# One-hot comparisons one group at a time, gathers released by TensorE's progress, and alternating TensorE groups in the two SAGE layers of a graph kernel

**Profile.** The page is one execution under the profiler, slowest core; times in us unless marked ns, Lnnn a source line. Parts: engine busy times, 40 slices in busy tenths (PEclk is TensorE's granted clock), DMA queues, the critical chain, the costliest instruction groups (busy, mean ns, idle before and its releaser), DMA issues.

```text
span 7776.7 us, 195149 instructions
## 1 busy us (share of the span) xinstructions
PE 5466.2 (70%) x50548; PEld 3980.7 (51%) x50549; DVE 4877.0 (63%) x14801; ACT 3047.8 (39%) x7424; POOL 5059.1 (65%) x4726
## 2 busy tenths in 40 slices
PE   3677777777774647777777777435788884888887
PEld 3565656565652236666666666323444442444444
DVE  7556565555556557777777777575666663555565
ACT  2111111111112125555555555413555552666665
POOL 1776767676760137777777777026777774777777
PEclk9656565755655765555555555568999997999999
DMA  4223232323223433233333333034555553444444
GB/s 123 57 56 77 56 77 56 78 56 77 56 67 123 134 70 54 54 54 54 54 54 54 54 54 53 18 95 99 124 124 124 125 124 93 118 119 115 117 121 111
DMA packets 600101, 647.29 MB, mean 83 GB/s; under 512 B 331120, under 2 KB 490354, under 8 KB 599664
## 3 DMA queue, kind: packets, MB, share of 16 engines
q0 software_dynamic: 190000, 384.58, 24.5%
q1 hardware_dynamic: 338379, 238.04, 10.6%
q10 hardware_dynamic: 71640, 23.81, 1.2%
HBM read 562.39 MB, written 83.23 MB: 83 GB/s over the span
## 4 chain that ended last, share of the span: by engine, by line
DVE 27%; POOL 20%; issue 18%; DMA 16%; PE 7%; DVEq 6%; SPq 3%; ACT 1%; POOLq 1%; ACTq 0%
POOL rows L652 14%; DMA acc<-list_dst 10%; POOL acc L672 6%; DMA acc<-y_d 2%; DVE acc L1940 2%; DVE acc L1754 2%; DVEq L632 1%; DVE den L1937 1%; DVE acc L1806 1%; DMA acc<-in_x 1%; DMA acc<-t_part,acc 1%; DVE acc L1753 1%; PE psa L1427 1%; PE psa L1687 1%; DVE acc L1803 1%
## 5 line engine op out<-in xcount | busy, mean ns | idle before, releaser
L652 POOL DMA_INDIRECT rows<-t_gat,idx x3168 | 3082.0, 973 | 1143.0 <-issue 965.4
L672 POOL DMA_INDIRECT acc<-t_part,acc x1400 | 1821.8, 1301 | 546.1 <-issue 457.2
L1427 PE MATMUL psa<-rhs,rows 128*128 128x176 f32 (+1 forms) x6336 | 1757.5, 439 | 335.7 <-DVEq L1959 278.6
L1427 PEld LDWEIGHTS psa<-rhs,rows 128*128 128x128 f32 x6336 | 1533.7, 318 | 478.6 <-DVEq L1959 316.5
L1232 ACT ACTIVATE acc<-psa 128x384 bf16<-128x384 f32 x3200 | 1290.0, 508 | 885.2 <-PE psa L1506 735.8
L1133 ACT ACTIVATE oht<-psc 22x1024 bf16<-22x1024 bf16 x408 | 412.9, 1012 | 1475.8 <-PE psc L1383 1383.6
L1506 PE MATMUL psa<-den,rhs 125*32 125x384 bf16 x12800 | 787.8, 341 | 198.1 <-ACT acc L1232 154.0
L1413 PE MATMUL psc<-oh,wgt 128*8 128x22 f32 (+1 forms) x6336 | 288.9, 205 | 524.6 <-ACT wgt L1144 520.7
L1086 ACT ACTIVATE acc<-stg,acc 128x128 bf16<-128x128 f32 x1818 | 553.1, 387 | 197.9 <-issue 114.8
L1506 PEld LDWEIGHTS psa<-den,rhs 125*32 125x32 bf16 x12800 | 286.3, 96 | 651.8 <-ACT acc L1232 424.5
L1413 PEld LDWEIGHTS psc<-oh,wgt 128*8 128x8 f32 (+1 forms) x6336 | 232.9, 94 | 637.0 <-ACT wgt L1144 625.6
(11 more groups left out here) (348 smaller groups left out, 8165.4 us busy)
## 6 DMA issues: line engine op xcount, KB each, us to landing
rows<-list_src SPq DMA_DIRECT2D x200, 500.0 KB
rows<-t_gat,idx POOLq DMA_INDIRECT x3168
acc<-y_d SPq DMA_DIRECT2D x50, 1000.0 KB, 5.3
y_d<-stg SPq DMA_DIRECT2D x100, 250.0 KB, 2.8
acc<-t_part,acc POOLq DMA_INDIRECT x1400
acc<-t_sage SPq DMA_DIRECT2D x300, 62.5 KB
adw<-win_d SPq DMA_DIRECT2D x820, 2.2 KB
adw<-win_d SPq DMA_DIRECT2D x788, 0.4 KB
```

Of the source, the lines that this page charges most:

```text
L652: eng.indirect_dma_start(rows[:, j, 0:spec["width"]], None, spec["table"], bass.IndirectOffsetOnAxis(ap=idx[:, j:j + 1], axis=0)).then_inc ...
L672: eng.indirect_dma_start(h_prow[u][:, t, :], None, t_parts[layer], bass.IndirectOffsetOnAxis(ap=h_idx[u][:, t:t + 1], axis=0)).then_inc(h_ ...
L1427: last = eng.matmul(sums(half, q, h), rows[:, slot * TH + j, 0:D], right, start=(j == 2 * q), stop=(j == 2 * q + 1))
```

**Old kernel.**

- median of 3 runs: 7770.23 us (7768.27 to 7772.47)
- the profiled execution, its own time: 7778.59 us
- its span: 7776.7 us
- busy over the span: TensorE / VectorE / ScalarE / GpSimd: 5466.2 (70%) / 4877.0 (63%) / 3047.8 (39%) / 5059.1 (65%) us
- stretch 6600 to 7700 us, inside the second SAGE layer: TensorE / VectorE / ScalarE / GpSimd busy: 908.95 / 650.03 / 677.17 / 838.38 of 1100 us
- mean granted clock of TensorE in that stretch: 0.95

**Task.**

```python
def _sage_conv(x, src, dst, Wl, Wr, b):
    n = x.shape[0]
    msg = x[src]
    agg = jax.ops.segment_sum(msg, dst, num_segments=n)
    cnt = jax.ops.segment_sum(jnp.ones((src.shape[0],), x.dtype), dst, num_segments=n)
    agg = agg / jnp.maximum(cnt, 1.0)[:, None]
    return agg @ Wl.T + x @ Wr.T + b

h = _sage_conv(x, src, dst, Wl0, Wr0, b0)
h = jax.nn.relu(_bn_eval(h, g0, be0, rm0, rv0))
h = _sage_conv(h, src, dst, Wl1, Wr1, b1)
return _bn_eval(h, g1, be1, rm1, rv1)
# and around it: x = _layernorm(x + that)
```

**Patch.** On VectorE the one comparison of 128 x 2875 elements that makes a tile's target one-hots becomes 23 comparisons of 128 x 125 elements, each against one column of the target list; the last one alone is waited for. On GpSimd the second to seventh gather of a tile each wait until TensorE has done two more of that tile's fetch groups (2, 4, ... 12). On TensorE the segment products of one tile and the fetch groups of the next alternate one by one instead of in blocks of four; the transposes still follow the fetch group 7 and the weight products fetch group 11.

```diff
@@ gathers on GpSimd
                 for t in range(TP):
+                    if t:
+                        eng.wait_ge(hyb["gps"], (e + n0) * GP + (k * GP + 2 * t))
+                        eng.sem_inc(alone, 1)
                     eng.indirect_dma_start(h_prow[u][:, t, :], None, t_parts[layer],
@@ step on TensorE
             def step(e, t):
-                for first in range(0, GP, 4):
-                    for g in range(first, first + 4) if there(e, t - 1) else ():
+                for g in range(GP):
+                    if there(e, t - 1):
                         segment(e, t - 1, g)
-                    for g in range(first, first + 4) if there(e, t) else ():
+                    if there(e, t):
                         gather(e, t, g)
-                    if there(e, t - 2) and first == 4:
+                    if there(e, t - 2) and g == 7:
                         turn(e, t - 2)
-                    if there(e, t - 2) and first == 8:
+                    if there(e, t - 2) and g == 11:
                         products(e, t - 2)
                 for g in range(GP, GT) if there(e, t - 1) else ():
                     segment(e, t - 1, g)
@@ targets on VectorE
-                link(tt(oh_dst[u], iota1[:, 0:NP_].unsqueeze(1).to_broadcast([EP, GT, NP_]),
-                        h_dstm[:, 0:GT].unsqueeze(2).to_broadcast([EP, GT, NP_]), ALU.is_equal))
+                for g in range(GT):
+                    last = eng.tensor_scalar(oh_dst[u][:, g, :], iota1[:, 0:NP_], h_dstm[:, g:g + 1], None, ALU.is_equal)
+                link(last)
                 eng.sem_inc(hyb["ohd"], 1)
```

**After the run.** The edit hardly moved the run time (+0.26%).

| | median us | |
|---|---|---|
| before | 7770.02 | 7748.81 to 7796.38 |
| after | 7791.45 | 7760.58 to 7813.4 |
| ratio | 1.0026 | 95% interval 1.0019 to 1.0033 |

The account below looks back on a forecast made before the run. GpSimd was taken to bound a step at about 11.8 us, with list loads close behind at 10.8 us; a step of 11.1 us saves 0.7 us x 200 = 140 us, giving 7630 us, range 7450 to 7800 us.

Parts of the forecast that it names:

- The gain of 140 us: Whole kernel: a step of the two SAGE layers falls to 11.1 us, 0.7 us x 200 = 140 us less.
- The alternation was put at nothing: TensorE: one-by-one order feeds ScalarE's evictions more evenly; put at nothing, TensorE's own work being nearly continuous either way.
- Its rival for a slower kernel: TensorE: each switch between fetch group and segment product costs 0.03 us, 32 a step, 1 us; about 7900 us; slower 0.23.
- GpSimd was taken as the bound, 11.8 us a step: GpSimd, SAGE steps: seven gathers, 9.1 us of work and 2.7 us of gaps, about 11.8 us, hardly ever waiting.
- The stall of the gathers goes: GpSimd gets in between 23 short comparisons, breaking up a stall of 7 x (1.299 - 0.95) = 2.4 us per step.
- The comparisons should be no dearer: VectorE: 23 short comparisons should cost no more than the one of 3.16 us, as they need not wait for each other.
- its own sum of 3.5 us: VectorE: 23 comparisons at the 0.154 us of the smallest one, end to end, would take 3.5 us.
- The list loads hold the step at about 10.8 us: VectorE's source comparison: loads land 7.13 to 9.16 us after issue, 3.7 us to next issue; step not far below 10.8 us.
- The pacing was put at nothing: GpSimd's paced gathers spread the same traffic and were not expected to shorten the landing of the list loads.

**Why the prediction was wrong.**

Two steps of the prediction failed. The gain of 140 us rested on GpSimd as the engine that sets the step, and it does not: with the 23 comparisons alone a gather fell to 0.975 us and the kernel took 7764.81 us, 1.0002 of before. What held the step there were the list loads, with 55.8% of the chain of waits in the kernel before, and a loop of VectorE and TensorE. And the new order on TensorE was put at nothing, but it costs.

The main cause of the slower kernel is this order, by way of TensorE's switch between products of 32 columns (the fetch groups, four side by side) and products of 125 columns (the segments). Put back into blocks of four, with the other two parts kept, the kernel ran at 0.9992 of before; as changed it runs at 1.0026, and with the alternation alone at 1.0084. A pair of segment product and fetch group takes 0.58 us one by one and 0.38 us in blocks of four. With the fetch group as one product of 128 columns, so that nothing switches, the pair takes 0.33 us. Eight pairs in two blocks of four have four switches, one by one they have 16; in a step that is 8 switches against 32. A switch costs 0.09 us in blocks and 0.12 us on average one by one, which makes 3.2 us more for TensorE in a step. Its own work becomes 11.72 us, and no step inside a layer can be shorter. Before, steps were 11.48 us long in the median and 11.63 on average, of which TensorE needed about 11.72 - 3.2 = 8.5 us, so most of the 3.2 us went into time in which it had waited. Some 20 us in all were left by the medians of the runs; in the two profiled executions, which lie 41 us apart, the average step went from 11.63 to 11.92 us. The Trainium skill says in TensorEngine Tiling (Array Packing), Key Properties, that "Changing tiling mode (not just tile) drains the TensorE"; the 0.17 us in which no weights are loaded at every change of shape in the kernel after, and the 0.33 us pair without one, agree with it.

Taking only the switch away did not make the changed kernel faster: it ran at 1.0136. VectorE's 23 comparisons then had 24% of the chain of waits, TensorE waited 2.0 us a step for VectorE, and its granted clock fell to 0.83 and 0.86. The switch shows by itself once one comparison of 1.73 us stands in their place: 1.0021 with it and 0.9882 without.

Point by point:

- **The alternation was put at nothing.** This step failed, and it is the one that made the kernel slower. The prediction said that TensorE's work is nearly continuous either way, and took the order as free; TensorE in fact had about 3 us of a step to spare, and the order used them up. Its rival for a slower kernel had the right mechanism, a price per switch, but took 0.03 us for each of 32, with no row behind it; measured are 0.12 us. Its time of about 7900 us was too high all the same, as it laid the cost on top of a step that other engines hold, where it mostly filled TensorE's waiting.
- **GpSimd was taken as the bound, 11.8 us a step.** This step failed too, and the forecast gain went with it. GpSimd hardly waited because it was given work as early as it could take it, and not because the others waited for it. With the 23 comparisons alone it had 2.3 us a step less to do, its wait for TensorE rose from 43.2 to 340.0 us in a stretch of 1800 us, and the time was the same (1.0002).
- **The stall of the gathers goes.** Right: a gather fell from 1.299 to 0.982 us. The reason given, that GpSimd gets in between short comparisons, is not needed: with a single comparison of 1.73 us that reads one tensor, and no gap in it, a gather took 0.963 us. The old comparison read two tensors. But the number of tensors does not decide alone: beside the source comparison, which reads one tensor and does 2048 elements in 0.78 us, gathers took up to 1.47 us. The Trainium skill says in SBUF — State Buffer, SBUF: two separate sides, that VectorE and GpSimd share a port pair, which one of them holds for a whole instruction: VectorE in a two-port mode, or with two SBUF inputs against a GpSimd operation that reads SBUF. A gather of 3.24 us beside the two-input comparison and none over 1.02 us beside the one of 1.73 us agree; which mode a comparison ran in no run here shows.
- **The comparisons should be no dearer.** Wrong: its own sum of 3.5 us was already above the 3.16 us of the one comparison, and the 23 take 3.96 us, 0.17 us each. They lie in a loop that the prediction missed: VectorE finishes a tile, combines the sums of the next, makes the one-hots and adds the transposed sums, and only then TensorE's weight products can run, for which VectorE waits. With the 23 comparisons and blocks of four TensorE waited there 1.6 us a step, before 0.7 us; with the 23 comparisons alone they had 26% of the chain of waits, the one comparison had 4%. With one comparison of 1.73 us in their place and blocks of four, the time was 0.9899 of before. How much of that 1% is the shorter loop and how much the gathers without stalls was not separated.
- **The list loads hold the step at about 10.8 us.** Right that they are a second bound, too low in its size: the sum took the shorter of its two landings, 7.13 us, and with the other, 9.16 us, it gives 12.9. With both others out of the way they had 55.1% of the chain, and the median step was 11.21 us.
- **The pacing was put at nothing.** Right: without it the changed kernel ran at 1.0021, with it at 1.0026, intervals overlapping.

That the 7791.45 us lie inside the stated range of 7450 to 7800 us is no merit of the sum: the gain that it was built on did not come, and the cost that it left out did.

**What to carry to other kernels.**

An engine whose queue never runs empty need not be the bound: ask what would be shorter if it were faster, and look for the loop through the other engines' program order. Before interleaving products of different tile shapes on TensorE, count the switches and price one from a place in the trace where the shape changes; here 24 more a step made 3.2 us more for TensorE, and the kernel slower. GpSimd's gathers can run at full speed beside one long comparison on VectorE, as they did beside the one-input form of 1.73 us, but look at each form in the trace. That form compared all groups with one column and so does not make the one-hots that the kernel needs; whether one instruction can make them without slowing the gathers was not tried. When such work lies in a loop, its whole length counts: 23 short pieces took 3.96 us where one long instruction took 3.16.

**What was not expected of the hardware.**

- With less work TensorE can make a kernel slower. One by one without the switch of shape, but with the long comparisons, the kernel ran at 1.0136 of before, though a pair fell from 0.58 to 0.33 us. TensorE waited 2.0 us a step for VectorE, and its granted clock was 0.83 and 0.86 in two stretches of 800 us, that is, part of them at 1.2 GHz in place of 2.4; in the changed kernel, where it is busy almost throughout, it was 1.00 and 0.97. That the lower clock made the difference is argued from these rows, not shown by a run of its own.
- 23 comparisons of 125 bf16 elements that wait for nothing in between start 0.17 us apart. As one instruction of the same one-input form the 2875 elements took 1.73 us, 0.075 us for each 125, so each piece cost about 0.1 us more.
- A gather is not slowed by every long comparison: 330 of them met the one-input comparison of 1.73 us and none took over 1.02 us, while the one-input comparison of 2048 elements in 0.78 us drew gathers out to 1.47 us and the two-input one of 3.16 us to 3.92 us.
- One one-input comparison of 2875 bf16 elements took 1.73 us, where the two-input form took 3.16 us.
